# One activation table set, a query norm by logarithm and halved sums in a decoder layer

## What was changed

One table set is loaded on ScalarE ahead of the first step. Softplus takes the temperatures from a small early load and its steps stand earlier in the orders. The inverse length of a query is exp(-0.5 ln(s)) on ScalarE and one Newton step on VectorE; the embedding is added as a bias where the transposed queries are copied out. The first two layer norms' sums are written in halves of 128 rows, and the third norm with its sum, its moments and its store is done in halves. The gates' factor has fewer dependent steps. The mask has two parts in place of three; it and the identity are loaded behind the weight chunks, and the weights of the feed-forward's output (load:0:4) between two row turns of batch 1. All orders are new; that of SyncE is shown.

```diff
-NEWTON_STEPS = 3
-NEWTON_OPS = 1 + 1 + 3 * NEWTON_STEPS + 1
-RSQRT_MAGIC = float(0x5F3759DF)
+NEWTON_OPS = 4
...
     "sync": """
-        pack:0:0 load:0:0 pack:0:1 xT:0:0 pack:0:2 load:0:1 pack:0:3 load:0:2 pack:1:0 load:0:3 load:0:4 pack:1:1
-        cT:0:0 pack:1:2 pack:1:3 z2:0:0 stack_k:0:0 stack_q:0:0 stack_q:0:1 stack_k:0:1 stack_q:0:2 stack_k:0:2
-        stack_k:0:3 m_turn:0:0 m_turn:0:1 m_turn:0:2 stack_q:0:3 stack_k:1:0 stack_q:1:0 stack_q:1:1 stack_k:1:1
-        m_turn:0:3 stack_k:1:2 stack_q:1:2 stack_q:1:3 m_turn:1:0 stack_k:1:3 m_turn:1:1 m_turn:1:2 m_turn:1:3
-        norm3:0:0 norm3:1:0
+        xT:0:0 pack:0:0 load:0:0 pack:0:1 pack:0:2 load:0:1 pack:0:3 load:0:2 pack:1:0 pack:1:1 load:0:3 pack:1:2
+        pack:1:3 z2:0:0 cT:0:0 stack_q:0:0 stack_k:0:0 stack_q:0:1 stack_q:0:2 stack_k:0:1 stack_k:0:2 m_turn:0:0
+        stack_k:0:3 stack_q:0:3 m_turn:0:1 stack_k:1:0 stack_k:1:1 stack_q:1:0 m_turn:0:2 stack_q:1:1 stack_q:1:2
+        m_turn:0:3 stack_k:1:2 stack_k:1:3 stack_q:1:3 m_turn:1:0 m_turn:1:1 load:0:4 m_turn:1:2 m_turn:1:3
+        norm3:0:0 norm3:0:1 norm3:1:0 norm3:1:1
...
-        x_again, out_s = z[:, 0, :, :], z[:, 2, :, :]
+        x_again = z[:, 0, :, :]
...
+        out_s = [x1, h_rows]
...
-                    if i == 1:
+                    if i == 0:
+                        sp.dma_start(columns_s[:, :], bias_columns).then_inc(columns_loaded, 16)
+                    elif i == 1:
                         sp.dma_start(rope_s[:, :, :], rope).then_inc(rope_loaded, 16)
-                    elif i == 2:
-                        sp.dma_start(mask_s[:, :], mask).then_inc(mask_loaded, 16)
-                    elif i == 3:
-                        sp.dma_start(ident[:, :], identity).then_inc(ident_loaded, 16)
+                sp.dma_start(mask_s[:, :], mask).then_inc(mask_loaded, 16)
+                sp.dma_start(ident[:, :], identity).then_inc(ident_loaded, 16)
...
-                        sp.wait_ge(layer_done[2], b + 1)
-                        sp.dma_start(rows(out, b), out_s).then_inc(out_stored, 16)
-                sp.wait_ge(out_stored, 16 * B)
+                        sp.wait_ge(layer_done[2], b * T + i + 1)
+                        sp.dma_start(rows(out, b)[:, i, :], out_s[b][:, i, :]).then_inc(out_stored, 16)
+                sp.wait_ge(out_stored, 16 * B * T)
...
-                        inverse_std(2, b)
+                        t = i
+                        n = b * T + t + 1
+                        pool.wait_ge(moments_done[2], n)
+                        nc.gpsimd.tensor_scalar(var_eps[:, 2, t:t + 1], moments[:, 2, t, 1:2], EPS, None, ALU.add)\
+                            .then_inc(var_done[2], 1)
+                        pool.wait_ge(var_done[2], n)
+                        nc.gpsimd.tensor_tensor(rstd[:, 2, t:t + 1], var_eps[:, 2, t:t + 1], power[:, 0:1], ALU.pow)\
+                            .then_inc(rstd_done[2], 1)
...
+                act.preload_act_table_set("natural_log_exp_and_others")
...
+                    elif name == "qlog":
+
+                        act.wait_ge(newton_done, b * NEWTON_OPS + 1)
+                        nc.scalar.activation(q_inv[:, :], q_ss[:, :], ACT.Ln).then_inc(q_log_done, 1)
+                        act.wait_ge(q_log_done, b + 1)
+                        nc.scalar.activation(q_inv[:, :], q_inv[:, :], ACT.Exp, scale=-0.5).then_inc(q_rough_done, 1)
...
-                        copy(fq_high[:, :, :], step, fq_high_done)
+                        act.wait_ge(qe_scaled, 1)
+                        biased(fq_high, step, column["qe"], fq_high_done)
...
-                            dve.wait_ge(vectors_loaded, 16)
+                            dve.wait_ge(columns_loaded, 16)
...
-                            by_d = row["qe"].rearrange("p (h d) -> p h d", d=D3)
-                            wide_scale = head_scale[:, :].rearrange("p (h o) -> p h o", o=1).to_broadcast([P, H3, D3])
-                            nc.vector.tensor_tensor(by_d, by_d, wide_scale, ALU.mult).then_inc(qe_scaled, 1)
+                            nc.vector.tensor_tensor(column["qe"], column["qe"], head_scale[:, H3:], ALU.mult)\
+                                .then_inc(qe_scaled, 1)
...
-                        normed(2, b, out_s)
+                        t = i
+                        dve.wait_ge(rstd_done[2], b * T + t + 1)
+                        if b:
+                            dve.wait_ge(*ring.is_ready("hT", b, 0))
+                        else:
+                            dve.wait_ge(z_done[1], Z_PARTS * B)
+                        nc.vector.tensor_scalar(out_s[b][:, t, :], z[:, 2, t, :], moments[:, 2, t, 0:1],
+                                                rstd[:, 2, t:t + 1], ALU.subtract, ALU.mult).then_inc(layer_done[2], 1)
...
-                        n = 2 + 3 * i
-                        if i == 0:
-                            squared(b, 1)
-                            newton(b, 2, nc.vector.tensor_scalar(q_inv[:, :].bitcast(I32), q_ss[:, :].bitcast(I32), -0.5,
-                                                                 RSQRT_MAGIC, ALU.mult, ALU.add))
-                        squared(b, n)
-                        newton(b, n + 1, nc.vector.scalar_tensor_tensor(q_step[:, :], q_inv[:, :], -0.5, q_inv[:, :],
-                                                                        ALU.mult, ALU.mult))
-                        squared(b, n + 1)
-                        newton(b, n + 2, nc.vector.tensor_tensor(q_step[:, :], q_step[:, :], q_ss[:, :], ALU.mult))
-                        squared(b, n + 2)
-                        newton(b, n + 3, nc.vector.scalar_tensor_tensor(q_inv[:, :], q_step[:, :], 1.5, q_inv[:, :],
-                                                                        ALU.add, ALU.mult))
-                        if i == NEWTON_STEPS - 1:
-                            dve.wait_ge(qe_scaled, 1)
-                            squared(b, n + 3)
-                            by_t = q_inv[:, :].rearrange("p (t h) -> p t h", t=T)
-                            scale = head_scale[:, :].rearrange("p (o h) -> p o h", o=1).to_broadcast([P, T, H3])
-                            newton(b, n + 4, nc.vector.tensor_tensor(by_t, by_t, scale, ALU.mult))
+
+                        dve.wait_ge(q_rough_done, b + 1)
+                        dve.wait_ge(qe_scaled, 1)
+                        by_t, scaled_t = (tile[:, :].rearrange("p (t h) -> p t h", t=T) for tile in (q_inv, q_scaled))
+                        scale = head_scale[:, 0:H3].rearrange("p (o h) -> p o h", o=1).to_broadcast([P, T, H3])
+                        newton(b, 2, nc.vector.scalar_tensor_tensor(q_step[:, :], q_inv[:, :], -0.5, q_inv[:, :],
+                                                                    ALU.mult, ALU.mult))
+                        mark(nc.vector.tensor_tensor(scaled_t, by_t, scale, ALU.mult))
+                        squared(b, 2)
+                        newton(b, 3, nc.vector.tensor_tensor(q_step[:, :], q_step[:, :], q_ss[:, :], ALU.mult))
+                        squared(b, 3)
+                        settled()
+                        newton(b, 4, nc.vector.scalar_tensor_tensor(q_scaled[:, :], q_step[:, :], 1.5, q_scaled[:, :],
+                                                                    ALU.add, ALU.mult))
                     elif name == "scaled":
 
                         squared(b, NEWTON_OPS)
-                        inv = q_inv[:, :].rearrange("p (t h o) -> p t h o", t=T, o=1).to_broadcast(per_head)
-                        mark(nc.vector.tensor_tensor(by_head(fq), by_head(fq), inv, ALU.mult))
-                        settled()
-                        nc.vector.tensor_tensor(fq[:, :, :], fq[:, :, :], rows_of(row["qe"]), ALU.add).then_inc(fq_done, 1)
+                        inv = q_scaled[:, :].rearrange("p (t h o) -> p t h o", t=T, o=1).to_broadcast(per_head)
+                        nc.vector.tensor_tensor(by_head(fq), by_head(fq), inv, ALU.mult).then_inc(fq_done, 1)
                     elif name == "x2T":
 
                         low_part(x2_t_low, step, x2_t_high, x2_high_done, x2_low_done)
                     elif name == "fqT":
 
-                        low_part(fq_low, step, fq_high, fq_high_done, fq_low_done)
+                        dve.wait_ge(fq_high_done, b + 1)
+                        dve.wait_ge(qe_scaled, 1)
+                        for k in range(KC):
+                            ins = nc.vector.scalar_tensor_tensor(
+                                fq_low[:, k, :], both(ring.bank(*step))[:, k, :], column["qe"][:, k:k + 1],
+                                fq_high[:, k, :].bitcast(F32), ALU.add, ALU.subtract)
+                        ins.then_inc(fq_low_done, 1)
...
                     elif name == "sum3":
 
                         dve.wait_ge(factor_done, b + 1)
                         dve.wait_ge(x2_biased, b + 1)
                         dve.wait_ge(*ring.is_ready("ffn", b, 0))
-                        if b:
```

(124 more changed lines are left out.)

49 lines of the change are left out of this document (28 added, 21 removed).

## The computation

```python
def _L0_ffn_ref(x, ...):                      # 16 heads of 16
    q, k, v = heads(Wq, bq), heads(Wk, bk), heads(Wv, bv)
    q_norm = q / jnp.linalg.norm(q, axis=-1, keepdims=True)
    q_scaled = (q_norm + query_embedding[None]) * jax.nn.softplus(temperature)[None]
    attn = softmax(einsum('bhqd,bhkd->bhqk', q_scaled, k) / math.sqrt(hd))
    h = einsum('bhqk,bhkd->bhqd', attn, v)    # then back to (batch, row, 256)
    gates = softmax(h @ Wr.T + br)            # 15 routed heads, the best 3 kept
    sw = softmax(h @ Ws.T + bs)               # 2 shared weights
    shared_gates = 2 * sw[..., 0:1] * sw
    routed_gates = 2 * sw[..., 1:2] * gates * top3_mask * 3
    out = h * concat([shared_gates, routed_gates]).sum(-1, keepdims=True)
    return out @ Wp.T + bp

x = _layernorm(x + windowed_attention(x))     # 16 heads of 64, windows of 128, rotary
x = _layernorm(x + cross_attention(x, ctx))   # one head of 256
x = _layernorm(x + _L0_ffn_ref(x))            # x is (16, 256, 256), float32
```

## Where the time went without the edit

| | |
|---|---|
| time, median of 3 runs | 188.56 us (186.78 to 191.74) |
| profiled execution, its own time | 189.75 us |
| its span on the slowest core (others from 182.4) | 187.9 us |
| TensorE matmul busy | 171.7 us, 91% |
| of it the products on the warm tile (L624) | 18.1 us |
| VectorE, ScalarE, GpSimd busy | 131.8, 102.5, 64.9 us |
| chain that ended last | PE 63%, DMA 14%, ACT 7%, DVE 6%, issue 4% |

### Its profile

One profiled execution on the slowest core, in us unless ns is written; L12 is line 12 of the kernel. 1 busy time (PEld: TensorE's weight loads), 2 busy tenths in 40 slices (PEclk: granted clock), 3 DMA queues, 4 the chain that ended last, 5 costly groups with the idle time before them and its releaser, 6 DMA issues.

```text
span 187.9 us, 3976 instructions; the slowest of 8 cores (182.4 to 187.9 us)
## 1 busy us (share of the span) xinstructions
PE 171.7 (91%) x1292; PEld 130.4 (69%) x1292; DVE 131.8 (70%) x424; ACT 102.5 (55%) x289; POOL 64.9 (35%) x110
## 2 busy tenths in 40 slices
PE   2679899996999999699999999999998858999999
PEld 0559788883979897598888997776775334565653
DVE  0477897959986522594989884899888782837571
ACT  4237368870999268919468864333465251885100
POOL 2023779686327501246744914300306100000210
PEclk9999999999999699999999999999999996999999
DMA  5898766568930400013160003950005882000101
GB/s 130 262 293 239 223 170 171 171 142 234 233 125 0 112 3 0 3 46 69 56 147 21 5 0 68 198 130 1 4 5 107 167 178 54 2 4 0 59 0 56
DMA packets 13204, 18.28 MB, mean 97 GB/s; under 512 B 1088, under 2 KB 8320, under 8 KB 13184
## 3 DMA queue, kind: packets, MB, share of 16 engines
q1 hardware_dynamic: 13184, 18.03, 38.3%
HBM read 9.08 MB, written 0.52 MB: 51 GB/s over the span
## 4 chain that ended last, share of the span: by engine, by line
PE 63%; DMA 14%; ACT 7%; DVE 6%; issue 4%; SPq 3%; POOL 2%; ACTq 0%; DVEq 0%
PE y_bank L624 7%; PE y_bank L714 6%; PE bank L653 5%; PE bank L663 5%; PE bank L686 4%; DMA qk_t<-qk_rot 4%; PE bank L601 4%; DMA v<-in_w_qkv 4%; PE bank L864 4%; PE bank L592 4%; DMA wqkv_high<-wqkv_low 3%; PE bank L698 3%; PE bank L675 2%; PE bank L584 2%; ACT m_probs L1061 2%
## 5 line engine op out<-in xcount | busy, mean ns | idle before, releaser
L540 POOL TENSOR_SCALAR probs<-probs,row_inv 128x128 f32<-128x128 f32 x64 | 27.5, 449 | 39.8 <-DVE row_inv L1232 39.7
L951 ACT ACTIVATE probs<-scores,neg_max 128x128 f32<-128x128 f32 x64 | 28.4, 453 | 3.7 <-DVE neg_max L1223 3.6
L532 POOL TENSOR_TENSOR qk_rot<-qk_rot,rope_sin 128x512 f32<-128x512 f32 x16 | 22.1, 1388 | 17.1 <-DVE rope_sin L1211 17.0
L1241 DVE TENSOR_REDUCE m_max<-bank 128x2 f32<-128x512 f32 x32 | 20.3, 684 | 6.4 <-PE bank L832 6.2
L1223 DVE CUSTOM_DVE_ANT_0 scores<-bank,mask_s 128x128 f32<-128x128 f32 x64 | 19.3, 351 | 4.9 <-ACT probs L951 3.9
L1061 ACT ACTIVATE m_probs<-bank 128x512 f32<-128x512 f32 x32 | 16.8, 604 | 5.4 <-PE bank L850 4.2
L653 PE MATMUL bank<-x_t_high,wqkv_high 128*128 128x256 f32 x64 | 14.0, 301 | 6.0 <-DVE wqkv_low L1150 4.2
L516 POOL TENSOR_SCALAR var_eps<-moments 128x2 f32<-128x2 f32 x6 | 1.7, 279 | 51.4 <-DVE moments L1100 51.3
L624 PE MATMUL y_bank<-warm_tile 128*128 128x512 bf16 x72 | 18.1, 386 | 1.0 <-POOL warm_tile L522 1.0
L963 ACT ACTIVATE probs_t<-bank 128x384 f32<-128x384 f32 x32 | 13.8, 491 | 4.8 <-PE bank L686 3.9
L653 PEld LDWEIGHTS bank<-x_t_high,wqkv_high 128*128 128x128 f32 x64 | 10.4, 197 | 8.2 <-DVE wqkv_low L1150 5.5
(11 more groups left out here) (210 smaller groups left out, 405.9 us busy)
## 6 DMA issues: line engine op xcount, KB each, us to landing
qk_t<-qk_rot SPq DMA_DIRECT2D x16, 256.0 KB, 3.8
wqkv_high<-wqkv_low SPq DMA_DIRECT2D x8, 256.0 KB, 4.3
v<-in_w_qkv SPq DMA_DIRECT2D x2, 512.0 KB, 8.7
m_probs<-in_w_out SPq DMA_DIRECT2D x1, 1024.0 KB, 8.2
fk_parts<-wqkv_low SPq DMA_DIRECT2D x4, 256.0 KB, 4.9
fq_parts<-wqkv_low SPq DMA_DIRECT2D x4, 256.0 KB, 4.6
vectors_s<-in_vectors SPq DMA_DIRECT2D x1, 784.5 KB, 6.5
cross_ws<-in_cross_w SPq DMA_DIRECT2D x1, 768.0 KB, 8.2
```

Source lines behind the costliest of these rows:

```text
L532: nc.gpsimd.tensor_tensor(tile, tile, both(rope_sin[n % 2]), ALU.add).then_inc(rot_done, 1)
L540: ins = nc.gpsimd.tensor_scalar(tile, tile, row_inv[:, n % STAT_SLOTS, t:t + 1], 1.0, ALU.mult, ALU.mult)
L951: ins = nc.scalar.activation(probs[:, n % P_SLOTS, lo:hi], scores[:, n % S_SLOTS, lo:hi], ACT.Exp, bias=neg_max[:, at, t:t + 1], scale=-1. ...
L1241: nc.vector.tensor_reduce(m_max[:, quad % 2, at:at + 2], both(ring.bank("m_scores", b, m)), AX.X, ALU.max, negate=True).then_inc(m_max_don ...
```

## Measured

Change in run time: -3.9%.

The changed kernel takes 181.08 us (median; before 188.56 us). The ratio to the kernel before is 0.961 with a 95% interval of 0.955 to 0.967: faster by 4%.

What follows compares the result with a forecast made beforehand. It took the waits of TensorE's real work as the bound. Gains of 1.7, 2.5 and 0.4 us sum to 4.6 us, less 0.4 us for new waits: 188.56 less 4.2, about 184.4 us, 8 in 10 between 180.8 and 188.2 us.

Steps and rivals of the forecast that it cites:

- the one table set: On ScalarE, one set loaded at the start removes two loads of about 1.28 us each; TensorE gains its 1.7 us wait.
- the query norm together with the earlier stack of keys: Batch 1's shorter query norm and last stack of keys issued earlier: together 2.5 of TensorE's 3.6 us of waits.
- The new form: Batch 1's query norm: some 2.2 us estimated, 0.5 us given back for split transposed copies, 1.3 us net gain.
- what else the new orders do: Waits that the new orders create: 0.4 us taken off the summed gain.
- relieved time elsewhere: VectorE time relieved elsewhere: hidden behind TensorE, so no gain counted.
- the third layer norm, LN3, in halves: At the end, before the store: half of LN3's 0.74 us overlaps, but extra waits cost some; 0.4 us gain.
- The way it named to end slower: Mask, identity and feed-forward output weights each some 3 us late, gains drowned in waits: 193 us; slower by over 2%: 0.11.

## Afterwards

### Why the time fell in the forecast range, and where the terms failed

The main cause of the measured 4% is a pair: the new orders and the shorter path to the scaled queries. Alone, the new orders made the kernel no faster (ratio 1.007, 1.001 to 1.013), because TensorE then stood 4.47 us waiting for queries that the three Newton steps and the embedding's sum delivered too late. Alone, all the code in the old orders gave 0.990 (0.983 to 0.996), as much as the table set by itself. Together they gave 0.961. With only the three steps put back into the changed kernel TensorE waited 2.95 us for the queries again, and the time was 185.5 us, not 181.08 us. The new orders with the table set and the short norm, but without the rest of the code, gave 0.975 (two executions, no interval), so the pair carries most of the gain and not all of it. In TensorE's idle time, from the first scores to the last product that is not filler, on cores at full clock: 7.2 to 7.8 us before, 2.4 to 2.5 us after, 5.4 to 5.5 us with the three steps put back, 6.9 to 7.2 us with all the code in the old orders.

The prediction was 184.4 us (180.8 to 188.2), a gain of 4.2 us; the gain was 7.5 us, and the time lies 0.3 us inside the range. That it lies inside is partly luck: the terms were priced one by one in the order of before, where neither the orders nor the norm shows its worth. Point by point:

- It gave 1.7 us to the one table set, bounded by TensorE's wait on the low half of an attention output. The table set alone in the kernel before gained 2.0 us (186.36 us beside 188.36 us, ratio 0.989, 0.985 to 0.994), and that wait fell from 1.7 us to 0.2 us or less. Right in cause and nearly in size. But it does not add to the orders: with the new orders alone that wait was gone too, though both loads were still there (from 76.1 us on core 1, where batch 0's first sum starts at 76.5 us).
- It gave 2.5 us to the query norm together with the earlier stack of keys, out of 3.6 us of waits for stacks. The waits did vanish, but by the orders: they were gone with the new orders and the old norm, and stayed at 1.4 to 2.2 us with the short norm in the old orders. And 3.6 us was the slowest core's; others waited 1.0 to 2.7 us. On that core the granted clock then stood at 0.50 from 156.1 to 159.5 us, behind a wait of 2.7 us, so these waits cost it more than the prediction counted. The new form itself came out as estimated: 1.97 us from the logarithm to the scaled queries (2.2 us in the prediction), where the old one took 3.97 us. What that does was mis-sized: nothing to be seen in the old orders (1.4 to 2.2 us of waits for stacks with all the code, 1.0 to 3.8 us with the table set alone), and 4.4 us by the times (2.95 us by the waits) in the new ones, where the transposed queries stand earlier. The step that failed was to price the norm by the waits of the old order. With all the code in the old orders TensorE also idled some 1.3 us more behind batch 0's first sum than with the table set alone; which part of the code costs that is open.
- It put what else the new orders do at minus 0.4 us, and relieved time elsewhere behind TensorE. The sign was wrong for the changed kernel: there the orders took waits away. From the first scores to the first sum of batch 0 TensorE idled 3.4 to 3.5 us before and 0.7 to 0.9 us after, 2.6 us less. The table set alone took 1.7 us of that. The wait of 1.4 us on the low half of the output weights, plain in the waits of the kernel before, was not priced. It hung on a subtraction on VectorE, which takes some 1.24 us undisturbed and took over 3.2 us; with one step moved in VectorE's order it took 1.78 us, and TensorE idled 1.1 us less. So these two waits are about all of the 2.6 us. Without the short norm, though, the orders do create a wait, of 4.47 us, far more than 0.4 us.
- It gave 0.4 us to the third layer norm, LN3, in halves; the end became 1.3 us shorter (3.6 to 2.3 us), and mostly not for that. Before, the last filler products ended 0.8 to 1.2 us after the store had landed. With halved stores and 38 filler products the end was 3.7 us; with a whole store and 30 products 2.6 us. The filler's length set most of the end, and halving gave the last 0.3 us. The 8 products went to the middle of the kernel, so what the shorter end gives on balance is not shown.
- The way it named to end slower, a late mask and identity or late output weights of the feed-forward, did not come. Mask and identity landed by 20.0 us on every core, before the first scores there. These are 2 us later after (23.1 against 21.1 us in the median), some 1.5 us of it the unit moved ahead of them. The output weights, issued at 152.4 us, landed 2.7 us later and were first read at 160.6 us.

A table load took 1283 ns in every trace. The Trainium skill (ScalarE: Activation LUTs, What ACT_TABLE_LOAD costs) states the same 1283 ns and adds a drain of about 1380 ns for every switch; the trace agrees on the load, and by these figures two switches would be 5.3 us, an estimate, where taking both away gained 2.0 us of time. No drain shows beside the loads of the kernel before: the first began 0.02 us after the activation ahead of it, and the next instruction 0.01 us after each load's end.

### What to carry to other kernels

A shorter chain can be worth nothing in an order that was made for the long one, as here, and a new order can gain nothing while its inputs come late: change both, and run each alone to see which holds which. Price a step by the wait that it will cause in the new order. A stage's length doesn't compare between orders that put different work into it; TensorE's idle time in it did here. Look at the end for filler that outlasts the last store.
